# Passing the last group's later stages two images at a time

### What does this kernel compute?

```python
B, H, W, C = 16, 48, 48, 64

# L0: focal modulation (needs a mean over each whole image)
q, ctx, gates = split(x @ Wf + bf)
for l, k in enumerate((k0, k1, k2)):               # depthwise 3x3, 5x5, 7x7
    ctx = gelu(dwconv_same(ctx, k));  ctx_all += ctx * gates[..., l:l + 1]
ctx_all += gelu(mean(ctx, axis=(1, 2))) * gates[..., 3:]
out = layernorm(q * (ctx_all @ Wh + bh)) @ Wp + bp

# L1: row-wise quantised gated linear layer, per pixel
a, b = split(fp8_linear(layernorm(x), w1));  out = fp8_linear(relu(a) * b, w2)

# L2: 7x7 circular depthwise convolutions as gates, a scan of 8 steps, @ W_out
# L3: deformable 3x3 convolution
offsets = conv3x3(x, offset_w) + offset_b          # 9 points (dy, dx) for each pixel
out = einsum(bilinear_samples(x, offsets), kernel) + bias
```

### What does the change do?

The parts of a group now begin at stage C: the last group runs A and B with four images, then C, L, D and F with its first two, then C, L, D and F with the other two. D and F of the first pair overwrite the region, so the second pair's context rows are stored to a DRAM tensor (`kept`) when C of the first pair begins, and loaded back (`refill`) when its F no longer needs the region. For that the region is laid out image by image. Between the pairs, C's first loads of the second pair are issued when it enters C. `plan` spaces tiles by the time between parts in place of groups. The other groups keep four images throughout; counts of semaphores follow the parts.

```diff
-            parts_of_group.append(Part(G, first, n, G * NI + first, turn, 4 + 2 * len(parts_of_group)))
+            parts_of_group.append(Part(G, first, n, G * NI + first, turn, 2 + 4 * len(parts_of_group)))
...
+        self.kept = nc.dram_tensor("ctx_kept", (PP, NI * (C + 4) * RW), FP32).ap()
...
 class StageC:
-    STEPS = [2, 8, 8, 4] + [8, 9, 12, 8] * (NI - 1) + [8, 9, 7, 6] + [8, 2, 7, 1]
+    @staticmethod
+    def steps(n):
+        return [2, 8, 8, 4] + [8, 9, 12, 8] * (n - 1) + [8, 9, 7, 6] + [8, 2, 7, 1] * (2 if n == 1 else 1)
...
+    def refill(self, sp, P):
+
+        n = (C + 4) * RW
+        sp.wait_ge(self.S.c_kept, 16)
+        sp.dma_start(self.T.flat[:, n * P.first:n * (P.first + P.n)], self.T.kept[:, n * P.first:n * (P.first + P.n)]).then_inc(self.S.c_r_in, 16)
...
         if k == 0:
-            self.st.enter(sp, G, 2)
+            self.st.enter(sp, P.G, P.stage)
+            if P.first:
+                self.first(sp, P)
+            elif P.n < NI:
+                n = (C + 4) * RW * P.n
+                sp.dma_start(T.kept[:, n:], T.flat[:, n:]).then_inc(S.c_kept, 16)
...
 class StageL:
-    STEPS = [6, 8] + [14, 7, 10, 10, 10, 9, 8] * (NI - 1) + [14, 8, 6, 10, 10, 8, 12] + [1]
+    @staticmethod
+    def steps(n):
+        return [6, 8] + [14, 7, 10, 10, 10, 9, 8] * (n - 1) + [14, 8, 6, 10, 10, 8, 12] + [1]
...
-        if k == 3 * P.n + 3 and P.G + 1 < NGRP:
+        if k == 3 * P.n + 3 and P.first + P.n < NI:
+            sp.wait_ge(S.f_ta_free, 14 * P.base + self.turn_h(P.n - 1) + 8)
+            self.refill(sp, next(Q for Q in PARTS[P.G] if Q.first > P.first))
+        elif k == 3 * P.n + 3 and P.G + 1 < NGRP:
             self.after.first(sp, P.G + 1)
...
     order = []
     for G, group in enumerate(PARTS):
-        for s, kind in enumerate((StageA, StageB, StageC, StageL)):
-            for k, w in enumerate(kind.STEPS):
-                order.append((s, G, k, w))
-                if kind is StageL and k == StageL.HEAD + 2 * StageL.PER + 2:
-                    order.append((4, group[0], 0, StageD.steps(group[0].n)[0]))
-        for c, P in enumerate(group):
+        for s, kind in enumerate((StageA, StageB)):
+            order += [(s, G, k, w) for k, w in enumerate(kind.STEPS)]
+        for P in group:
+            order += [(2, P, k, w) for k, w in enumerate(StageC.steps(P.n))]
+            first_d = (4, P, 0, StageD.steps(P.n)[0])
+            behind = {1: len(StageL.steps(1)) - 1, 2: StageL.HEAD + StageL.PER + 4}.get(P.n, StageL.HEAD + 2 * StageL.PER + 2)
+            for k, w in enumerate(StageL.steps(P.n)):
+                order.append((3, P, k, w))
+                if k == behind:
+                    order.append(first_d)
             order += [(4, P, k, w) for k, w in enumerate(StageD.steps(P.n)) if w and k]
-            last = [(5, P, k, w) for k, w in enumerate(StageF.steps(P.n))]
-            if c + 1 < len(group):
-                last.insert(-1, (4, group[c + 1], 0, StageD.steps(group[c + 1].n)[0]))
-            order += last
+            order += [(5, P, k, w) for k, w in enumerate(StageF.steps(P.n))]
...
         if s == 5 and StageF.placed(P, k) is not None:
-            if n % NI == 0:
-                starts.append(clock)
-            n += 1
-    spaces = [(b - a) / (NI * J) for a, b in zip(starts, starts[1:])] + [9.0]
+            if StageF.placed(P, k) == 0:
+                starts.append((clock, P.n))
+    spaces = []
+    for (a, many), (b, _) in zip(starts, starts[1:]):
+        spaces += [(b - a) / (many * J)] * many
+    spaces += [9.0] * (B - len(spaces))
...
-            due += spaces[(tiles - 1) // (NI * J)]
+            due += spaces[(tiles - 1) // J]
...
-        T.R = ctx.enter_context(nc.sbuf_tensor("region", [PP, C + 4, NI, RW], FP32))
-        flat = T.R[:, :, :, :].rearrange("p c b r -> p (c b r)")
+        region = ctx.enter_context(nc.sbuf_tensor("region", [PP, NI, C + 4, RW], FP32))
+        T.R = region[:, :, :, :].rearrange("p b c r -> p c b r")
+        flat = region[:, :, :, :].rearrange("p b c r -> p (b c r)")
```

More of the change, by code:

```diff
@@ L52, with parts_of, in_slot, nth @@
 OB = (0, 4 * LB[0], 4 * (LB[0] + LB[1]))
+Part = namedtuple("Part", "G first n base turn stage")
+def parts_of(sizes):
+    parts, turn = [], 0
+    for G, group in enumerate(sizes):
+        first, parts_of_group = 0, []
+        for n in group:
+            parts_of_group.append(Part(G, first, n, G * NI + first, turn, 2 + 4 * len(parts_of_group)))
+            first, turn = first + n, turn + 1
+        parts.append(parts_of_group)
+    return parts
+PARTS = parts_of([(NI,)] * (NGRP - 1) + [(2, 2)])
+def in_slot(P, u, ring, n):
+    before = sum(1 for group in PARTS for Q in group if Q.turn < P.turn for m in range(Q.n) if m % ring == u)
+    return before + sum(1 for m in range(n) if m % ring == u)
+def nth(P, m, ring=2):
+    return in_slot(P, m % ring, ring, m + 1)
 class Link:
@@ L413, in of @@
     def of(self, P, offset, m):
-        return P.G * self.USES + 2 * NI + 2 * P.first + offset + m
+        return P.G * self.USES + NI + 3 * P.first + offset + m
     def act_square(self, act, xs, sq, i):
@@ L755, in sp @@
         if k == 16:
-            self.after.first(sp, G)
+            self.after.first(sp, PARTS[G][0])
         if k == 18:
@@ L887, in turns, with load_q, load_x, first @@
         return base if second or k == 0 else base + per
-    def load_q(self, sp, G, m):
+    def load_q(self, sp, P, m):
         S = self.S
-        pair_dma(self.nc, sp, self.qs[:, m % 2, :, :], self.qd, G * NI + m, (S.c_q_in0, S.c_q_in1)[m % 2], True)
-    def load_x(self, sp, G, m):
+        pair_dma(self.nc, sp, self.qs[:, m % 2, :, :], self.qd, P.base + m, (S.c_q_in0, S.c_q_in1)[m % 2], True)
+    def load_x(self, sp, P, m):
         S = self.S
-        pair_dma(self.nc, sp, self.xs[:, m % 2, :, :], self.xd, G * NI + m, (S.c_x_in0, S.c_x_in1)[m % 2], True)
-    def first(self, sp, G):
+        pair_dma(self.nc, sp, self.xs[:, m % 2, :, :], self.xd, P.base + m, (S.c_x_in0, S.c_x_in1)[m % 2], True)
+    def first(self, sp, P):
         S = self.S
@@ L902, in first, with sp @@
                 sp.dma_start(t[W:PITCH, u, :, :].rearrange("p r c -> p (r c)"), self.T.zgap[:, 0:NR * C]).then_inc(sem[u], 16)
[L903 to L908, removed]
+        for u in range(min(2, P.n)):
+            self.load_q(sp, P, u)
+            self.load_x(sp, P, u)
+    def refill(self, sp, P):
+        n = (C + 4) * RW
+        sp.wait_ge(self.S.c_kept, 16)
+        sp.dma_start(self.T.flat[:, n * P.first:n * (P.first + P.n)], self.T.kept[:, n * P.first:n * (P.first + P.n)]).then_inc(self.S.c_r_in, 16)
+    def sp(self, sp, P, k):
+        nc, T, S = self.nc, self.T, self.S
         k, p = divmod(k, 4)
@@ L912, in sp, with pe @@
         out = (S.c_out0, S.c_out1)
+        end = max(P.n, 2) + 1
         if k == 0:
-            self.st.enter(sp, G, 2)
[L916 to L919, removed]
-            m = k - 2
[L921 to L931, removed]
-            for u in range(2):
-                sp.wait_ge(out[u], 64 * (G + 1))
-            self.after.load(sp, G, 2)
+            self.st.enter(sp, P.G, P.stage)
[4 more added lines that the diff above has]
+                sp.dma_start(T.kept[:, n:], T.flat[:, n:]).then_inc(S.c_kept, 16)
+        if 1 <= k <= 2 and k + 1 < P.n:
+            sp.wait_ge(S.c_xo, P.base + k)
+            self.load_q(sp, P, k + 1)
+        if 2 <= k < P.n + 2:
+            m = k - 2
+            sp.wait_ge(S.c_x1, P.base + m + 1)
+            pair_dma(nc, sp, self.xs[:, m % 2, :, :], self.od, P.base + m, out[m % 2], False)
+            if m + 2 < P.n:
+                sp.wait_ge(out[m % 2], 32 * nth(P, m))
+                sp.wait_ge(self.gn.S.gn_reduced, self.gn.of(P, 0, m) + 1)
+                self.load_x(sp, P, m + 2)
+            elif P.n <= 2:
+                sp.wait_ge(out[m % 2], 32 * nth(P, m))
+                self.after.load(sp, P, m)
+        if P.n > 2 and 3 <= k < end:
+            self.after.load(sp, P, k - 3)
+        if k == end:
+            for u in range(2):
+                upto(sp, out[u], 32 * in_slot(P, u, 2, P.n))
+            if P.n > 2:
+                for m in range(P.n - 2, min(3, P.n)):
+                    self.after.load(sp, P, m)
+            if P.n < NI and not P.first:
+                sp.wait_ge(S.c_kept, 16)
             self.st.leave(sp)
-    def pe(self, pe, G, k):
+    def pe(self, pe, P, k):
         nc, T, S, gn = self.nc, self.T, self.S, self.gn
@@ L941, in pe @@
         if k == 0 and p == 0:
-            self.st.enter(pe, G, 2)
+            self.st.enter(pe, P.G, P.stage)
         m, t2, m2 = k - 1, self.turns(k, True, 6), self.turns(k, True, 3)
         t1, m1 = self.turns(k, False, 6), self.turns(k, False, 3)
-        if 1 <= k <= NI and p == 0:
-            pe.wait_ge(S.c_aug, NI * G + m + 1)
+        if 1 <= k <= P.n and p == 0:
+            pe.wait_ge(S.c_aug, P.base + m + 1)
             for g in range(6):
```

(229 more changed lines are left out.)

157 lines of the change are left out of this document (80 added, 77 removed).

### Where does the old version spend its time?

The page is one execution under the profiler, slowest core; times in us unless marked ns, Lnnn a source line. Parts: engine busy times, 40 slices in busy tenths (PEclk is TensorE's granted clock), DMA queues, the critical chain, the costliest instruction groups (busy, mean ns, idle before and its releaser), DMA issues. The chain is left out here.

```text
span 5309.0 us, 92989 instructions
## 1 busy us (share of the span) xinstructions
PE 2998.5 (56%) x39574; PEld 2620.4 (49%) x39574; DVE 3307.6 (62%) x4087; ACT 1725.4 (32%) x3209; POOL 2858.2 (54%) x2614
## 2 busy tenths in 40 slices
PE   2873235659644466579644476489644563563323
PEld 2872135549533365469533465379533452453222
DVE  4357853575688756666689656665788655454333
ACT  1223434722234246422334246322333251240000
POOL 1000000375566666665576665765667666777776
PEclk9975655669767666759667766669666765655555
DMA  6541174558633576659533656569433756654333
GB/s 167 118 85 27 29 138 133 150 144 190 144 90 107 143 188 180 166 134 193 132 85 107 171 157 197 155 147 206 117 105 97 186 165 179 180 144 125 101 105 93
DMA packets 776761, 727.31 MB, mean 137 GB/s; under 512 B 575243, under 2 KB 677035, under 8 KB 771915
## 3 DMA queue, kind: packets, MB, share of 16 engines
q1 hardware_dynamic: 651931, 381.46, 31.2%
q0 software_dynamic: 124416, 339.90, 22.3%
HBM read 601.34 MB, written 136.73 MB: 139 GB/s over the span
## 5 line engine op out<-in xcount | busy, mean ns | idle before, releaser
L2171 POOL DMA_INDIRECT e_gb<-corner_table,e_idx x2592 | 2843.6, 1097 | 2431.4 <-DMA e_cws<-cw_all 1032.1
L2233 DVE TENSOR_TENSOR e_vw<-e_gb,e_pc 128x1024 f32<-128x1024 f32 x576 | 775.4, 1374 | 683.0 <-DMA e_gb<-corner_table,e_idx 658.0
L2199 PE MATMUL e_pv<-shifts,e_vw 128*128 128x128 f32 x2744 | 553.4, 373 | 378.5 <-DVE e_vw L2240 378.5
L2199 PEld LDWEIGHTS e_pv<-shifts,e_vw 128*128 128x128 f32 x2744 | 456.9, 195 | 412.5 <-DVE e_vw L2240 389.9
L488 PE MATMUL e_pw<-wk,e_vt 128*64 128x64 f32 (+1 forms) x2880 | 333.6, 290 | 462.9 <-DVE e_xr L2251 256.4
L488 PEld LDWEIGHTS e_pw<-wk,e_vt 128*64 128x64 f32 (+1 forms) x2880 | 286.8, 197 | 528.1 <-issue 292.0
L2209 ACT ACTIVATE e_vt<-e_pv 128x512 f32<-128x512 f32 x288 | 183.9, 638 | 801.3 <-PE e_pw L2199 792.4
L502 PE MATMUL b_p<-b_x,b_tt 100*100 100x96 f32 x4096 | 375.5, 251 | 2.0 <-ACT b_x L815 2.0
L502 PEld LDWEIGHTS b_p<-b_x,b_tt 100*100 100x100 f32 x4096 | 370.3, 169 | 2.4 <-issue 1.6
L489 PE MATMUL e_pw<-wk,e_vt 128*64 128x64 f32 (+1 forms) x2880 | 334.9, 291 | 0.0
L2240 DVE TENSOR_TENSOR e_vw<-e_vw 128x1152 f32<-128x1152 f32 x233 | 328.2, 1409 | 8.0
(11 more groups left out here) (310 smaller groups left out, 7070.2 us busy)
## 6 DMA issues: line engine op xcount, KB each, us to landing
e_gb<-corner_table,e_idx POOLq DMA_INDIRECT x2592
d_px<-x_halo SPq DMA_DIRECT2D x32, 1152.0 KB
corner_table<-f_xn SPq DMA_DIRECT2D x128, 288.0 KB
b_tt<-zl_copies SPq DMA_DIRECT2D x128, 273.0 KB, 4.7
b_tt<-zl_copies SPq DMA_DIRECT2D x128, 195.0 KB
f_xall<-xpad SPq DMA_DIRECT2D x10, 2400.0 KB
x_halo<-d_xo SPq DMA_DIRECT2D x128, 144.0 KB
d_wd<-wd_rows SPq DMA_DIRECT2D x8, 1890.0 KB
```

What stands on the lines that cost most here:

```text
L2171: nc.gpsimd.indirect_dma_start(self.gb[k][:, 4 * q:4 * q + 4, :].rearrange("p a c -> p (a c)"), None, T.table[m], off)\
L2199: last = nc.tensor.matmul(dst, vw[:, a, 2 * q:2 * q + nq, :].rearrange("p k c -> p (k c)"), T.ident[:, :], start=(a == 0), stop=(a == n - ...
L2233: v.tensor_tensor(dst, self.gb[k][:, 4 * k0:4 * k1, :].rearrange("p (k a) c -> p k a c", a=4), bc(w, [128, k1 - k0, 4, C], 3), ALU.mult).t ...
```

### How long did it take before?

| what | value |
|---|---|
| time, median of 3 runs | 5312.95 us (5307.84 to 5313.27) |
| span of the profiled execution | 5309.0 us |
| mean granted TensorE clock | 0.680 |
| GpSimd busy | 2858.2 us (54%) |
| VectorE busy | 3307.6 us (62%) |
| TensorE matmuls busy | 2998.5 us (56%) |
| ScalarE busy | 1725.4 us (32%) |
| gathers `e_gb<-corner_table,e_idx` | 2592, 2843.6 us, mean 1097 ns |

### What was predicted before the run?

It took the sampling gathers on GpSimd to set the end: first pair landing at 4255, plus 556 to the second pair's landing at 4811, plus 422 for 36 tiles and about 35, 5268, rounded to 5270 us; range 5190 to 5340.

### Faster or slower?

Faster: a run takes 1.0% less time than it did.

The changed kernel takes 5257.7 us (median; 5252.7 to 5273.4) against 5310.9 us (median of four runs) for the kernel before on the same chip: a ratio of 0.990, with an interval of 0.9877 to 0.9923. It is about 1% faster. The profiled executions span 5258.8 and 5309.0 us, 50.2 us apart.

What follows compares the result with a forecast made beforehand.

Steps and rivals of the forecast that it cites:

- 11.7 us a tile: Sampling stage on GpSimd at the end: nine gathers a tile, at 46 gathers in 60 us with the pipeline empty.
- 422 + 35 = 457: After the second pair's landing: 36 tiles at 11.7 us, 422 us, and about 35 us to start and to drain.
- The first landing: Last group's first pair: its sampling weights were to land at about 4255 us, 4198 from shorter stages plus 56.
- 209 from the shorter stages: First pair's modulation and linear stages, cut to 95 and 159 us, were to land its weights 209 us sooner, at 4198.
- 56 for the crowded tiles: Some 14 tiles of the group before, crowded ahead of the first landing at about 4 us each, were to add 56.
- The price of a crowded tile: Each crowded tile was to cost VectorE two products of 1.37 us and an addition, about 4 us.
- The strongest doubt: Linear stage: gathers at 1.24 us can't be packed closer, so 13.3 us a tile and about 5335 us; slower given 0.26.
- the 4300: The first pair's landing under the doubt, at 13.3 us a tile in the linear stage, instead of 4255.
- The seam: Between the pairs: rest of the tail stage, refill and first loads, estimated at 65 us.
- 95 + 159 + 237: A pair's stages in us: modulation 95, linear 159, depthwise and tail 237.
- the predicted 4811: Second pair's landing: 4255 plus 556 us for the seam and that pair's stages.

### Why was the prediction right, and where its terms were off?

- **What sets the end.** The prediction took 11.7 us a tile for the gathers with the pipeline empty, and the end as the second pair's landing (the start of the write of its first sampling weights, after which its tiles can begin) plus its tiles. The gathers go on at 46 to 47 in 60 us, and 445.5 us lie between that landing, 4813.3, and the end, 5258.8; it had 422 + 35 = 457. That the landing sets the end after the change was shown by a delay of 28.8 us in the load of the second pair's first weights: the changed kernel lost some 27 us (28.8 us between landing and end in the profiled execution), while the kernel before lost nothing measurable to the same edit (a delay of 31.9 us there), since its gathers were still busy with the first pair.
- **The main cause.** The first pair's weights land at 4266.4 instead of 4403.6 us, so its 36 gather tiles run under the second pair's stages. Of 288 tiles 37 are left when the second pair lands, instead of 43: 6 x 11.74 = 70 us less, while the landing itself comes 19.5 us later, from 4793.8 to 4813.3. The difference, 51 us, agrees with the 50.2 us between the spans. 37 is one more than the 36 tiles of the second pair itself, so that hardly more can be taken from behind it in this way; from here the landing itself would have to come earlier.
- **Neither half does it alone.** The denser spacing of the third group's tiles without the split made the kernel before slower, 5336 us: GpSimd stood still for 162 us until the last group's first weights landed. The split with the old spacing took 5361 us: both pairs landed 51 to 55 us earlier, but 51 tiles were left behind the second one.
- **The first landing.** Predicted 4255, measured 4266.4. Some 16 us come from ahead of the last group's stages: the weights of image 8, the first of the third group, landed at 3332.2 in this execution and at 3316.0 in that of before. Two other executions, of kernels whose code is the same as before up to that point, showed 3333.5 and 3315.1, so executions of the same code spread that far. From image 8's landing to the first pair's, 1087.6 us became 934.2, 153 us less; 152 were predicted, 209 from the shorter stages less 56 for the crowded tiles.
- **The price of a crowded tile**, a tile that moves into the stages ahead of a landing, was put at about 4 us, worked out from VectorE: two products and an addition. In the changed kernel with the old, wider spacing 13 and 14 tiles fewer lay ahead of the two landings, and these came 3.9 us earlier for each. The size was right, the working was not. In the linear stage, the one for which the prediction named VectorE as nearly full, a tile has no addition there: `plan` puts the tiles of that stage into `whole`, and TensorE sums their four parts instead, so VectorE has only the two products, 2.7 us (the kernel before makes 233 additions for 288 tiles). And in the linear stage of the changed kernel (3840 to 4000) GpSimd waits 0.5 us for buffers, where it waited 31.1 us before (3866 to 4120), and the chain of waits there runs along the gathers: that stage has come to the pace of GpSimd. The step that named VectorE's work as what a crowded tile costs there doesn't hold, and that the price came out near 4 us is luck in part. The gathers of that stretch, changed kernel (count, busy us, mean ns, idle us and what ended it):

```profile
L2237 POOL DMA_INDIRECT e_gb<-corner_table,e_idx x106 | 128.3, 1211 | 32.5 <-issue 32.0 <-DVE e_vw L2299 0.5
```

- **The strongest doubt**, that gathers can't be packed closer in the linear stage and a tile takes 13.3 us, was real there: 106 gathers in the 160 us above are 13.6 us a tile. It was not enough to turn the result: over the whole stretch from image 8's landing to the first pair's the 71 tiles that the order has there took 934 us, 13.2 us each, and the first pair landed at 4266, not near 4300. From 3316 us, where image 8 landed before, 71 tiles of 13.3 us give 4260, so the 4300 did not follow from that pace. Closer packing does cost something: in the kernel before with the denser spacing alone, with 216 tiles ahead of the last group's first landing where there had been 215, that stretch took 22.6 us longer.
- **The seam and the stages of the second pair.** From the first pair's landing to the second's the prediction allowed 65 us for the seam (what lies between the landing and the second pair's modulation) and 95 + 159 + 237 for modulation, the linear stage, and depthwise and tail, 556 in all; 546.9 were measured, by two errors against each other. So the second landing came within 3 us of the predicted 4811 by luck in part. The seam took 33.5 us, from the first landing to the second pair's first transposes of context rows at 4299.9. Modulation and linear took 256.6 us (254 predicted). The load of these rows from memory was issued at 4271.4, and what TensorE waited for at the seam, 6.8 us, was not that load but the stage's entry: the round trip through memory is hidden. Depthwise and tail took 257 us instead of 237 (4556.5 to 4813.3; 254 for the first pair, and 234 before, from 4169.5 to 4403.6: the 237 counts to the end of the write of the weights). Some of that is a wait that a pair adds: its second image is the last of the linear stage, so its rows go out to memory and come back before depthwise can sum them. The chain of the changed kernel shows it, for the first pair, as two transfers in a row:

```profile
4012.08 22.96 DMA x_all<-l_xs
...
4036.91 4.47 DMA d_xs<-x_all
...
4041.49 2.76 DVE gn_red L466
```

Before, one transfer of 15.1 us stood there, from 4169.5 to the same sum at 4184.6. Now it is 29.4 us for the first pair and 28.7 for the second (4556.5 to 4585.2), 14 us more for each; some 7 us of that are the load that follows, and the store itself takes 8 us longer, for a reason that is not shown. The rest of the longer depthwise and tail stages is not traced to one wait.

### What carries over to other kernels?

When a background stream fed in batches is left over at the end, count its items behind the last batch's landing, price them at the stream's own pace, and price an item under the stages at what it delays them: here 11.74 us behind the last landing against 3.9 us under the stages. Making an earlier batch ready sooner pays only if the batch before it is finished by then, so the order has to be respaced along with the split; each alone lost 0.5 to 1%. To see whether a landing sets the end or a backlog does, delay it by a known time and look whether the time follows.

### What did the hardware show that had not been expected?

A gather instruction takes longer in stages in which VectorE is busy: a mean of 1226 ns in the linear stage of the kernel before (3866 to 4120), where VectorE is busy for 50 to 56 of 60 us, and 1003 ns at the end (4860 to 5160), where it is busy for 21:

```profile
L2171 POOL DMA_INDIRECT e_gb<-corner_table,e_idx x147 | 180.3, 1226 | 73.8 <-issue 42.7 <-DVE e_vw L2233 31.1
```

```profile
L2171 POOL DMA_INDIRECT e_gb<-corner_table,e_idx x230 | 230.6, 1003 | 70.1 <-issue 70.1
```

What counts is not how busy VectorE is but what it reads. Of the 2592 gathers of the kernel before, 737 overlap no VectorE operation in time and take a mean of 949 ns; 887 overlap only reductions, reciprocals and operations with an operand in PSUM, such as the sampling products (`e_pc` lies in PSUM), and take 950; 101 lie beside copies and operations with a constant and take 1045. The 867 that overlap an operation on two operands in SBUF take 1379 ns, the longest 4087; in the linear stage 72 are of this kind, with a mean of 1497. At 3918.55 and 3921.14 us VectorE begins two operations on `l_g` and `l_eg`, both in SBUF, of 2.57 us each; the gathers begun at 3918.94 and 3922.24 take 2.99 and 2.29 us and end 0.8 us after the one and the other.
